# The last quarter of an attention layer in two halves, and a new instruction order behind it

**Trace summary.** One profiled execution on the slowest core, in us unless ns is written; L12 is line 12 of the kernel. 1 busy time (PEld: TensorE's weight loads), 2 busy tenths in 40 slices (PEclk: granted clock), 3 DMA queues, 4 the chain that ended last, 5 costly groups with the idle time before them and its releaser, 6 DMA issues.

```text
span 299.8 us, 7440 instructions; the slowest of 8 cores (290.3 to 299.8 us)
## 1 busy us (share of the span) xinstructions
PE 246.0 (82%) x2885; PEld 178.9 (60%) x2885; DVE 195.1 (65%) x595; ACT 158.1 (53%) x265; POOL 99.5 (33%) x105
## 2 busy tenths in 40 slices
PE   0276997909999788999988998677799999999993
PEld 0022534507676554557586986456588877878882
DVE  0013129607989989993574898799677745856874
ACT  1002225725899979997354654625365544545551
POOL 8000203513878879963160122002424000000010
PEclk9999999966999999995875799799859999999998
DMA  6999999999220100103004000000000000000000
GB/s 133 256 239 241 231 245 243 237 184 360 59 64 3 37 2 2 37 2 137 8 22 121 5 1 2 0 3 0 0 3 0 2 0 3 1 2 0 2 1 18
DMA packets 11538, 21.80 MB, mean 73 GB/s; under 512 B 7264, under 2 KB 8560, under 8 KB 10352
## 3 DMA queue, kind: packets, MB, share of 16 engines
q1 hardware_dynamic: 11216, 21.27, 28.9%
q10 hardware_dynamic: 288, 0.07, 0.1%
HBM read 19.88 MB, written 0.39 MB: 68 GB/s over the span
## 4 chain that ended last, share of the span: by engine, by line
PE 48%; DVE 19%; DMA 15%; issue 8%; ACT 4%; POOL 3%; SPq 1%; POOLq 0%; DVEq 0%; ACTq 0%
DMA IMAGES<-in_x 15%; PE PS L1332 11%; PE PS L1014 8%; PE PS L1321 6%; DVE BIG L959 3%; DVE HO L1375 2%; PE PS L789 2%; PE PS L442 2%; DVE XT L959 2%; DVE XO L1375 1%; PE PS L841 1%; PE PS L621 1%; ACT BIG L993 1%; DVE XS L492 1%; PE PS L1828 1%
## 5 line engine op out<-in xcount | busy, mean ns | idle before, releaser
L1332 PE MATMUL PS<-p_w,BIG 128*128 128x128 f32 x352 | 54.3, 288 | 3.3 <-DVE HO L1375 1.5
L1350 ACT ACTIVATE BIG<-PS,p_b 128x256 f32<-128x256 f32 x88 | 39.9, 474 | 25.0 <-PE PS L1321 16.4
L1332 PEld LDWEIGHTS PS<-p_w,BIG 128*128 128x128 f32 x352 | 45.7, 195 | 8.8 <-issue 4.8
L1321 PE MATMUL PS<-XS,WSPLIT 128*128 128x256 f32 x176 | 38.9, 333 | 1.1 <-DVE XS L492 0.7
L993 ACT ACTIVATE BIG<-BIG 128x1408 f32<-128x1408 f32 (+3 forms) x22 | 34.3, 1594 | 3.7 <-POOL BIG L959 2.0
L993 ACT ACTIVATE XT<-XT 128x1408 f32<-128x1408 f32 (+3 forms) x22 | 34.3, 1592 | 1.4 <-POOL XT L959 0.9
L959 POOL TENSOR_TENSOR BIG<-p_w,WORK 128x640 f32<-128x640 f32 (+3 forms) x20 | 29.6, 1496 | 7.8 <-PE PS L1014 6.3
L959 DVE TENSOR_TENSOR XT<-p_w,PS 128x1024 f32<-128x1024 f32 (+4 forms) x29 | 29.9, 1066 | 0.7 <-PE PS L1014 0.7
L1321 PEld LDWEIGHTS PS<-XS,WSPLIT 128*128 128x128 f32 x176 | 27.6, 211 | 3.8 <-DVE XS L492 1.4
L789 PE MATMUL PS<-IMAGES,p_rowmap 112*32 112x448 f32 x112 | 16.4, 718 | 16.4 <-DMA IMAGES<-in_x 16.4
L366 POOL TENSOR_TENSOR SMALL<-MV,HALFPOW 128x2 f32<-128x2 f32 x10 | 7.0, 700 | 57.6 <-DVE MV L355 57.6
(11 more groups left out here) (262 smaller groups left out, 418.1 us busy)
## 6 DMA issues: line engine op xcount, KB each, us to landing
IMAGES<-in_x SPq DMA_DIRECT2D x7, 1568.0 KB, 22.3
p_w<-in_w SPq DMA_DIRECT2D x2, 1024.0 KB, 5.7
XT<-in_x SPq DMA_DIRECT2D x1, 1568.0 KB, 28.0
p_w<-in_w SPq DMA_DIRECT2D x2, 544.0 KB, 5.5
LNB<-XA SPq DMA_DIRECT2D x32, 32.0 KB, 6.7
p_w<-in_w SPq DMA_DIRECT2D x3, 256.0 KB, 6.8
p_w<-in_w SPq DMA_DIRECT2D x1, 512.0 KB, 8.2
p_w<-in_w SPq DMA_DIRECT2D x1, 288.0 KB, 7.8
```

The source lines that it names most:

```text
L1321: ins = nc.tensor.matmul(PS[:, ZBANKS[k % 3], 0:2 * GC], w1_part(n, low, c), XS[:, g, :], start=low == 0, stop=low == 1)
L1332: ins = nc.tensor.matmul(PS[:, YBANKS[Y_OF[k] % 2], block(j, P)], HB[:, k % 3, block(TI * (j % 2) + j // 2, P)], down_weights(n, c), start ...
L1350: nc.scalar.activation(HB[:, k % 3, :], PS[:, ZBANKS[k % 3], 0:2 * GC], GELU[n], bias=w[f"b1_{n}"][:, c:c + 1]).then_inc(s_hact, 1)
```

**Old kernel.**

| what | value |
| --- | --- |
| time, median of 3 runs | 301.86 us |
| the profiled execution: time, span of its slowest core | 301.56 us, 299.8 us |
| spans of the 8 cores | 290.3 to 299.8 us |
| busy share of the span: PE, DVE, ACT, POOL | 82%, 65%, 53%, 33% |
| GpSimd, scaling of one quarter (L393, 128x512), each | 1.04 to 1.05 us |
| GpSimd, power of the last quarter (L343, 128x8), begun at 152.56 | 2.08 us |
| issue of the two reads of the own tokens, begun at 159.15 | 1.34 us |
| granted TensorE clock, 146 to 155, 155 to 164, 164 to 170, 170 to 178 us | 0.96, 0.50, 0.67, 1.00 |

**Computes.**

```python
h = _L0_tok_ref(x, L0_tok_W, L0_tok_b)                    # wavelet maps -> tokens
# attention: gate = sigmoid(u_i + q_t + c_t), scores = gate . w0, causal, scores @ emb
h = h + _L0_attn_ref(_layernorm(h), w1, w2, w3, b3, w0)
# experts of layer 0: routed by image, over all 64 images at once
logits = jnp.mean(x, axis=1) @ Wr + br                    # x = _layernorm(h)
routing_weights = softmax(logits)
expected_loads = routing_weights.sum(axis=0) * (N / B)
scale = where(expected_loads > capacity, capacity / expected_loads, 1.0)
routing_weights = softmax(routing_weights * scale)
top_w, top_i = top_k(routing_weights, 2)
h = h + _layer_norm(sum_e w_e * (gelu(x @ W1_e + b1_e) @ W2_e + b2_e) + x)
# then layers 1 to 3: attention and 8, 8 and 16 experts, each routed by token
```

**Modification.**

- The last quarter's attended tokens go to two banks, and its addition, square, variance, power, scaling and means are each done in two halves.
- The second quarter is scaled on VectorE instead of GpSimd.
- The core's own part of the last quarter is selected by two GpSimd passes (a multiplication and an addition) at the end of GpSimd's list, instead of one VectorE pass.
- The low part of layer 0's up weights is made in four subtractions of two chunks, the first in the attention part (`wd0`) and three (`first1` to `first3`) in the back, instead of one of eight chunks.
- The bias setup matmuls come in eight steps instead of four; the fillers (matmuls whose result nobody reads) change places and counts.
- All four BACK lists are ordered anew, and other banks follow from that.

```diff
-        BACK_PE = ("U0 U1 U2 base U3 U4 spread D0 D1 U5 a00:4 U6 D2 D3 a01:4 U7 a00:5 D4 D5 a01:5 D6 D7 U8 U9 U10 D8 D9 "
+        BACK_PE = ("U0 base U1 D0 U2 U3 spread U4 D1 a00:4 U5 U6 a01:4 D2 a00:5 D3 U7 D4 D5 a01:5 D6 D7 U8 U9 U10 D8 D9 "
...
-        BACK_ACT = ("G0 G1 G2 base spread G3 G4 a00:5 quarter0 G5 a01:5 G6 G7 quarter1 G8 G9 G10 G11 quarter2 G12 G13 "
+        BACK_ACT = ("G0 quarter0 quarter1 G1 base G2 spread G3 a00:5 a01:5 G4 G5 G6 G7 G8 G9 G10 G11 G12 G13 G14 a10:1 "
...
-        BACK_DVE = ("second split0 spread W0 W1 mix W2 W3 a00:6 split1 W4 W5 a01:6 W6 W7 f00:3 W8 f00:5 W9 W10 f00:7 W11 "
+        BACK_DVE = ("first1 first2 first3 spread W0 second W1 split0 W2 W3 a00:6 split1 W4 W5 a01:6 W6 W7 f00:3 W8 W9 "
...
-        BACK_POOL = ("eighth0 f00:2 f00:4 f01:2 f00:6 f01:4 f01:6 a10:8 a11:8 f10:4 eighth1 a20:1 eighth2 f11:4 eighth3 "
+        BACK_POOL = ("eighth0 f00:2 eighth1 f00:4 f00:6 f01:2 f01:4 f01:6 a10:8 a11:8 f10:4 a20:1 eighth2 f11:4 a21:1 "
...
@@ pooled_pe
             own_pe(pe, (NQ - 1,))
-            keep_busy(pe, 1, 6)
+            keep_busy(pe, 1, 2)
             pe.wait_ge(s_probs, 1)
...
-            keep_busy(pe, 1, 6)
+            keep_busy(pe, 1, 8)
...
@@ FRONT_PE, its end
-                    "G39 B2 G40 B3 G41 E0 O0 G42 A2 G43 S3 K3 T3 K2 A3 M1 O1 M2 O2 K6 M3")
+                    "G39 B5 G40 B6 G41 B7 O0 G42 A2 G43 S3 T3 E0 A3 M1 O1 K4 M2 O2 K4 M3")
@@ FRONT_ACT, its end
-                    "stk3 wa0 asq3 mean1 wa1 mean2 mean3")
+                    "stk3 wa0 asq3 asq4 mean1 wa1 mean2 mean3")
@@ FRONT_DVE, its end
-                    "d33 ared0 e35 d34 d35 d36 d37 d38 e39 own0 d39 d40 d41 stk2 hin1 d42 e43 d43 ared1 mask3 own1 hin2 "
-                    "stk3 ared2 own2 hin3 ared3 own3 biased0 aw0 asc3 wd0")
+                    "d33 ared0 e35 d34 d35 d36 d37 d38 e39 own0 d39 d40 d41 stk2 hin1 d42 e43 d43 own1 ared1 mask3 hin2 "
+                    "stk3 ared2 asc1 hin3 hin4 ared3 ared4 own2 ownmean0 asc3 biased0 aw0 asc4 wd0 ownmean1")
@@ FRONT_POOL, its end
-                    "p23 p24 p25 p26 p27 p28 p30 p31 p32 p33 p34 arstd0 p36 p37 p38 p40 p41 p42 arstd1 arstd2 arstd3")
+                    "p23 p24 p25 p26 p27 p28 p30 p31 p32 p33 p34 arstd0 p36 p37 p38 p40 p41 p42 arstd1 arstd2 arstd3 arstd4 own3")
...
         def scores_pe(pe, q):
+            b = ring.claim(pe, ("st", 0, q))
+            if q == NQ - 1:
+                pe.wait_ge(s_fill, 1)
+                keep_busy(pe, b, 4)
...
+        def half_rstd_pool(p, i):
+            S, n, j = halves(i)
+            p.wait_ge(S["var"], n)
+            nc.gpsimd.tensor_tensor(LNS[:, 3, first_of(i):first_of(i) + 4], LNS[:, 2, first_of(i):first_of(i) + 4], HALFPOW[:, 0:4], ALU.pow
+                                    ).then_inc(S["rstd"], 1)
...
+        def own_of_last_pool(p):
+            p.wait_ge(ln1_first["centred"], 1)
+            p.wait_ge(ln1["centred"], NQ)
+            p.wait_ge(own_h, NQ)
+            pool_chain.link(p, nc.gpsimd.tensor_tensor(OWN_PART, HQ[NQ - 1], w["own"][:, NQ - 1:NQ].unsqueeze(2).broadcast_to([P, 8, D]), ALU.mult))
+            nc.gpsimd.tensor_tensor(OWN_H, OWN_H, OWN_PART, ALU.add).then_inc(own_h, 1)
```

More of the change, by code:

```diff
@@ L150, in build @@
         BLOCKS = [(n, g) for n in range(4) for g in range(MG)]
-        BACK_PE = ("U0 U1 U2 base U3 U4 spread D0 D1 U5 a00:4 U6 D2 D3 a01:4 U7 a00:5 D4 D5 a01:5 D6 D7 U8 U9 U10 D8 D9 "
[11 rows of a table removed]
-        BACK_ACT = ("G0 G1 G2 base spread G3 G4 a00:5 quarter0 G5 a01:5 G6 G7 quarter1 G8 G9 G10 G11 quarter2 G12 G13 "
[6 rows of a table removed]
-        BACK_DVE = ("second split0 spread W0 W1 mix W2 W3 a00:6 split1 W4 W5 a01:6 W6 W7 f00:3 W8 f00:5 W9 W10 f00:7 W11 "
[8 rows of a table removed]
-        BACK_POOL = ("eighth0 f00:2 f00:4 f01:2 f00:6 f01:4 f01:6 a10:8 a11:8 f10:4 eighth1 a20:1 eighth2 f11:4 eighth3 "
-                    "a21:1 a20:11 eighth4 eighth5 a21:11 eighth6 eighth7 f20:4 a30:8 f21:4 f30:2 a31:8 f30:4 f31:2 f31:4")
+        BACK_PE = ("U0 base U1 D0 U2 U3 spread U4 D1 a00:4 U5 U6 a01:4 D2 a00:5 D3 U7 D4 D5 a01:5 D6 D7 U8 U9 U10 D8 D9 "
[11 rows of a table added]
+        BACK_ACT = ("G0 quarter0 quarter1 G1 base G2 spread G3 a00:5 a01:5 G4 G5 G6 G7 G8 G9 G10 G11 G12 G13 G14 a10:1 "
[6 rows of a table added]
+        BACK_DVE = ("first1 first2 first3 spread W0 second W1 split0 W2 W3 a00:6 split1 W4 W5 a01:6 W6 W7 f00:3 W8 W9 "
[8 rows of a table added]
+        BACK_POOL = ("eighth0 f00:2 eighth1 f00:4 f00:6 f01:2 f01:4 f01:6 a10:8 a11:8 f10:4 a20:1 eighth2 f11:4 a21:1 "
+                    "a20:11 eighth3 a21:11 eighth4 f20:4 eighth5 a30:8 eighth6 eighth7 f21:4 a31:8 f30:2 f31:2 f30:4 "
+                    "f31:4")
         BACK_BANKS = {("weights", 0): ((6,), (5,)), ("bias", 0): ((7,), (6,)), ("x", 1): ((5,), (7,)),
@@ L183, in build @@
                       ("p", 1): ((7,), (7,)), ("o", 1): ((5, 6), (5, 6)), ("tokens", 1): ((7,), (5,)),
[L184 to L187, removed]
[3 rows of a table removed]
-                      ("o", 3): ((7,), (5,)), ("tokens", 3): ((6,), (6,)), ("logits", 3): ((5, 6), (5, 6)),
+                      ("logits", 1): ((5, 6), (5, 6)), ("weights", 1): ((7,), (6,)), ("bias", 1): ((5,), (5,)),
+                      ("x", 2): ((7,), (5,)), ("k", 2): ((6, 7), (6, 7)), ("c", 2): ((5,), (6,)),
+                      ("w", 2): ((6,), (7,)), ("r", 2): ((7,), (5,)), ("o", 2): ((6, 7), (6, 7)),
+                      ("tokens", 2): ((5,), (7,)), ("logits", 2): ((5, 6), (5, 6)), ("weights", 2): ((5,), (7,)),
[3 rows of a table added]
+                      ("o", 3): ((5,), (5,)), ("tokens", 3): ((7,), (6,)), ("logits", 3): ((5, 6), (5, 6)),
                       ("weights", 3): ((7,), (7,)), ("bias", 3): ((6,), (5,))}
@@ L524, in split_experts_of_2_act, with split_weights_dve @@
                                      scale=w["lng"][:, e:e + 1]).then_inc(s_whigh, 1)
-        def split_weights_dve(v, n):
+        def split_weights_dve(v, n, first=0, count=None):
+            count = count or NCH[n]
             v.wait_ge(s_whigh, n + 1)
-            nc.vector.tensor_tensor(w1_part(n, 1, 0, NCH[n]), w[f"w1_{n}"][:, :], w1_part(n, 0, 0, NCH[n]).bitcast(F32), ALU.subtract
-                                    ).then_inc(s_wsplit, 1)
+            nc.vector.tensor_tensor(w1_part(n, 1, first, count), w[f"w1_{n}"][:, P * first:P * (first + count)],
+                                    w1_part(n, 0, first, count).bitcast(F32), ALU.subtract).then_inc(s_wsplit, 1)
         def split_expert_of_2(v, e):
@@ L619, in setup_b1_pe @@
                 pe.wait_ge(s_ss, NQ - 1)
-            for c in range(4 * part, 4 * part + 4):
+            for c in range(2 * part, 2 * part + 2):
                 ins = nc.tensor.matmul(PS[:, 0, c:c + 1], w["w1_2"][0:64, c * P:(c + 1) * P], w["lnb"][0:64, c // 2:c // 2 + 1],
                                        start=True, stop=True)
-            if part == 3:
+            if part == 7:
                 ins.then_inc(s_b1, 1)
@@ L632, in token_means_pe, with sum_own_means @@
             ins.then_inc(s_mean, 1)
-        def add_own_means(v):
+        def sum_own_means(v):
             masked = TABLE_MEANS[:, 0:32].rearrange("p (q s) -> p q s", q=NQ)
@@ L640, in add_own_means @@
             nc.vector.tensor_reduce(OWN_MEAN, TABLE_MEANS[:, 0:32].rearrange("p (q s) -> p s q", q=NQ), AX.X, ALU.add).then_inc(s_own_mean, 1)
+        def add_own_means(v):
             v.wait_ge(s_own_mean, 1)
-            v.wait_ge(own_h, NQ)
+            v.wait_ge(own_h, NQ - 1)
             nc.vector.scalar_tensor_tensor(out=OWN_H, in0=OWN_MEAN.unsqueeze(2).broadcast_to([P, 8, D]), scalar=1.0 / D, in1=OWN_H,
@@ L707, in build @@
         OWN_H = LNB[:, NJ:NJ + 8, :]
+        OWN_PART = SS
         OWN_ROWS = XM[:, 512:1024].rearrange("p (m e) -> p m e", e=D)
@@ L740, in build @@
                        "xm": (2, 5, 6, 7),
-                       "own": (4,)}
+                       "own": (4,),
+                       "half": (6,)}
         def steps(order):
@@ L837, in maps_copy, with tokens_pe @@
             copy(ZS[:, u // 2, :, :, i:i + 8], PS[:, b, 0:64].rearrange("p (h r n) -> p r h n", h=2, r=4)).then_inc(s_zs, 1)
-        def tokens_pe(bank, q, weights, stop):
+        def tokens_pe(bank, q, weights, stop, cols=512):
             for r in range(4):
-                ins = nc.tensor.matmul(PS[32 * r:32 * r + 32, bank, :], ZS[:, q, r, :, :].rearrange("p h i -> p (h i)"), weights,
+                ins = nc.tensor.matmul(PS[32 * r:32 * r + 32, bank, 0:cols], ZS[:, q, r, :, :].rearrange("p h i -> p (h i)"), weights,
                                        start=True, stop=stop, skip_group_check=not stop)
@@ L1020, in scores_pe @@
         def scores_pe(pe, q):
+            b = ring.claim(pe, ("st", 0, q))
+            if q == NQ - 1:
+                pe.wait_ge(s_fill, 1)
+                keep_busy(pe, b, 4)
             pe.wait_ge(*((s_ss, q + 1) if q < NQ - 1 else (s_ss_first, 1)))
```

(108 more changed lines are left out.)

**After the run.** The kernel now needs 2.0% more time.

| | before | changed |
| --- | --- | --- |
| time, median of 3 runs | 301.86 us (301.83 to 303.97) | 307.55 us (305.73 to 308.67) |
| ratio, 95% interval | | 1.0195 [1.0133, 1.0257] |
| profiled execution: time, span of its slowest core | 301.56, 299.8 us | 305.73, 304.0 us |

Measured again in four runs, among 13 runs of the kernel before with a median of 302.34 us, the changed kernel took 309.25 us, ratio 1.0203 [1.0037, 1.0368]. Ratios leave disturbed runs out and the medians of the experiments do not, so the two need not agree; some ratios rest on few runs (two of ten with the casts put back, three of ten with the casts on a semaphore of their own), and the profiled executions of three experiments (the casts put back, the own tokens on VectorE, the new front alone) were disturbed ones, of whose intervals only differences of 2 us and more are read.

A forecast was written before the change was run, and what follows sets the result against it. One chain across the engines was taken to bound the kernel: last quarter's attention, norm, token means, pooled routing, layer 0's experts. 301.9 + 3.3 + 1 - 1 = 305.2, predicted as 305.0 us, range 299.5 to 308.5.

The forecast's parts named there:

- The main cause: ScalarE, behind the experts' first activation, stands before two weight casts from 163.4 until the last weight load lands at 169.1.
- The dates of the chain: Own-token stores begin near 158.0, reads at 162.9; the last weight load is issued near 164.3 and lands near 169.1.
- +3.3 us at the fourth activation: In layer 0's experts, step 3, at 169.18 before, runs near 172.5: 3.3 us late.
- the clock: TensorE idles during ScalarE's stall and its clock, 0.50 in that stretch, may rise later: about 1 us more.
- the later stages: Behind the stall, the later stages and less casting there give about 1 us back.
- The front's gain: Before the experts, halved norm and means save about 1.2 us, fewer fillers 1.0; first activation near 163, not 165.20.
- slower by over 1%: Outcome for the whole kernel's time, given chance 0.50, against 0.36 for within 1% and 0.14 for faster by over 1%.
- The strongest way to the other side: Layer 0 has enough slack to take up the stall while the reordered back saves 2 us; the time is 300 us.

The follow-up runs named there:

- the casts put back: The changed kernel with only the two weight casts moved back to about their old places in ScalarE's list: 303.96 us, ratio 0.9907.
- the new front alone: The changed kernel's attention and pooled parts with the expert lists and banks of the kernel before: 303.91 us, ratio 1.004.

**Why the prediction was right, and where it was too small.**

**The main cause, as forecast and shown.** The forecast was that ScalarE, in its new order, would stand in front of two weight casts until the last weight load landed, about 5.7 us, and so keep the experts' next activation from TensorE. It stood for 5.4 to 6.8 us on all eight cores in the changed kernel's profile. With that wait alone removed, the casts waiting on the load they read and everything else as changed, the kernel took 303.63 us beside 303.20 for the kernel before (ratio 0.9992 [0.9938, 1.0046]), against ratios of 1.0195 and 1.0203 with it. The wait is the whole measured loss, about 6 us.

**Both halves are needed.** Moving the casts up in the kernel before cost nothing (303.44 us, ratio 1.0013 [0.9969, 1.0056]), since there the load had landed on seven of eight cores by the time ScalarE came to the casts. Leaving the casts up and bringing the load forward, by selecting the last quarter's own tokens on VectorE again, cost nothing either (303.03 us, ratio 0.9972 [0.9909, 1.0036]); the wait was then 0.2 to 3.4 us. The load was issued 3.5 to 4.0 us ahead of the first activation in the kernel before and 1.5 to 2.8 us behind it in the changed one: the casts became early and the load late in one change, and a shared semaphore tied the casts to a load whose data they do not read: what they read had been issued at 142.04 us on the slowest core and landed 5.1 us later. The Trainium skill, page "TensorE: Matmul & The Clock Gate", section "Architectural detail: the array is 16× 32×32, not 1× 128×128", states that ScalarE's queue is a strict FIFO; the trace agrees, as the activation behind the casts ran at 168.56 although TensorE had its input ready at 162.14, over 6 us sooner.

**The dates of the chain: too late, and in part lucky.** The forecast put the first activation near 163, the stores at 158.0, the load's issue at 164.3 and its landing at 169.1. On the slowest core they were 160.23, 156.46, 163.01 and 167.50, all 1.3 to 2.8 us sooner. The date of the stores does not follow from its own terms: 154.31 plus two GpSimd passes of 1.04 us is 156.4. With 156.4 the same steps end in a landing at 167.4, as measured, and in a wait of 4.0 us behind an activation at 163. On that core the wait was 6.8 us, since the activation too came 2.8 us sooner. So the chain of causes was right, and its length of 5.7 us came from two dates that were off to the same side.

**The mis-sized main term: +3.3 us at the fourth activation.** The activations are those of the experts, counted from the first of layer 0; all intervals from here on are means over the eight cores of one profiled execution. Counted from the 39th gate activation of the attention, the first expert activation came 2.7 us sooner than before, the step from there to the fourth took 9.1 us instead of 4.5, and so the fourth came 1.9 us late and not 3.3 (1.2 us in the second measurement). One part shows on the slowest core: the casts ended at 168.66 and the fourth activation began 1.2 us later, where the forecast had 2.2.

**The second mis-sized term: the clock.** The forecast allowed 1 us for a clock that rises late. From the 4th to the 16th activation the changed kernel took 14.7 us instead of 12.6: 2.1 us. The granted clock over these steps was 0.91 to 1.00 on the cores of the kernel before, 0.63 to 0.88 on those of the changed kernel, and 0.87 to 1.00 with the wait removed. Two cores of the changed kernel, 164 to 170 and 170 to 178 us (us, busy time of PE, PEld, DVE, ACT and POOL with counts, then the clock, DMA share, GB/s):

```profile
core 2: us, PE busy (x) PEld busy (x) DVE busy (x) ACT busy (x) POOL busy (x), PEclk, DMA share, GB/s
164.00:170.00 6.00, 4.07 (x18) 3.74 (x18) 2.13 (x8) 3.96 (x11) 1.82 (x3) 0.50 0.00 0
170.00:178.00 8.00, 8.00 (x34) 7.26 (x34) 4.51 (x21) 2.21 (x6) 0.30 (x1) 0.50 0.00 0
...
core 5: us, PE busy (x) PEld busy (x) DVE busy (x) ACT busy (x) POOL busy (x), PEclk, DMA share, GB/s
164.00:170.00 6.00, 1.10 (x6) 0.99 (x7) 0.22 (x2) 2.43 (x7) 2.51 (x4) 0.78 0.37 109
170.00:178.00 8.00, 8.00 (x35) 6.96 (x35) 4.69 (x17) 2.67 (x7) 0.04 (x1) 0.52 0.00 0
```

TensorE is busy in all 8 us after the wait and runs them at 0.50 and 0.52, the lower level of 1.2 GHz; with the wait removed the same steps took 12.4 us. The Trainium skill, page "TensorE: Matmul & The Clock Gate", section "What's actually happening", says that the throttled clock is the default and that activity releases it; that agrees with the rows of core 5, where an idle TensorE (1.10 us busy of 6) stands ahead of a slow stretch. On cores 0, 4 and 6, whose waits had ended by 160.3 us, the stretch from 170 to 178 us ran at 1.00. The price differs by core: these steps took 13.1 us at 0.88 on core 0 and 16.4 us at 0.63 on core 3, where they took 12.0 to 13.1 us on the cores of the kernel before.

**The failed step: the later stages were to give about 1 us back.** In sum they gave nothing. The joint between layers 0 and 1, from the 16th to the 17th activation, grew from 11.4 to 14.0 us, and everything behind it shrank from 107.2 to 105.4 us: 0.8 us lost instead of 1 gained. The slowest core of the kernel before, timeline, 191 to 195 us, and that of the changed kernel, 196 to 199 us:

```profile
191.57 1.42 PE L1321 MATMUL PS<-XS,WSPLIT 128*128 128x256 f32 x6
...
192.30 0.48 ACT L1350 ACTIVATE BIG<-PS,p_b 128x256 f32<-128x256 f32 x1
...
194.13 0.21 ACT L1513 ACTIVATE RV<-RV 128x2 f32<-128x2 f32 x1
```

```profile
196.21 0.77 PE L1408 MATMUL PS<-XS,WSPLIT 128*128 128x256 f32 x2
...
197.04 0.20 ACT L1600 ACTIVATE RV<-RV 128x2 f32<-128x2 f32 x1 [0.17 <-DVE RV L406]
197.26 1.28 ACT L512 ACT_TABLE_LOAD   x1
...
198.55 0.20 ACT L512 ACTIVATE TABLE<-HALFPOW 128x1 f32<-128x1 f32 x1
198.66 0.46 ACT L1437 ACTIVATE BIG<-PS,p_b 128x256 f32<-128x256 f32 x1
```

The new list places layer 1's first activation (the last row) behind the routing's tanh (L1600), which waits for VectorE, and a table load comes between them. In the kernel before it ran at 192.30, ahead of the tanh at 194.13 and with its table load done. The changed kernel's TensorE had the input ready at 196.98 (L1408), 1.7 us ahead of the activation. That is 1.7 of the 3.1 us by which the joint grew between these two cores; the rest was lost before TensorE began that input, 11.7 us behind the 16th activation instead of 10.3. All five executions profiled with the new expert lists have a mean of 14.0 to 14.4 us here; the three with the old lists, one of them with the new front, have 11.4 to 11.7, so the lists make the difference. That this one place in the list makes half of it was read from the rows and not tried.

**The front's gain came out about as forecast.** The forecast was about 2.2 us, the first activation near 163 instead of 165.20. From the end of the attention's last gate to the first activation the changed kernel took 19.0 us instead of 24.1, but its last five gate steps took 11.0 us instead of 8.6. That leaves a gain of 2.7 us in this execution, 1.9 us in the second measurement (10.6 and 20.2), and 2.2 us with the wait removed (10.0 and 20.5).

**The sum.** The forecast's terms were 3.3 us late at the fourth activation, 1 for the clock and 1 back: 301.9 + 3.3 + 1 - 1 = 305.2, given as 305.0 (299.5 to 308.5). Measured on the mean core they were 1.9, 2.1 and 0.8 lost: 4.7 us before the terms are rounded, in place of 3.3, with the first term too large, the second too small and the third of the wrong sign. Put another way, the step with the wait cost 4.6 us, the slow steps behind it 2.1 and the later stages 0.8, and the front gave 2.7 back. With the wait removed the same sum comes out 1.9 us under the kernel before, a gain that its times (303.63 beside 303.20 us) do not show. The time of the slowest core grew by 5.7 us to 307.55, inside the range, and slower by over 1%, which had the largest chance. The strongest way to the other side, that layer 0 takes up the stall while the back saves 2 us, did not happen: the step to the 4th activation grew by 4.6 us, the steps behind it grew too, and the 1.8 us saved behind the joint were less than the 2.6 lost in it.

**What to carry to other kernels.**

A reordered list can move a wait to where it hurts without touching it: for each instruction that moves forward, look up what its semaphore counts, and when the last of those transfers is issued in the new kernel, not in the old one. Let a semaphore count only what the waiter reads; here a semaphore of its own for one load was worth 2% and made the early casts free. A stall that empties TensorE can cost more than the stall: the step with the wait grew by 4.6 us here, and the twelve steps behind it by 2.1 us, run at a lower granted clock.

**What the runs showed that was not expected.**

- The last five gate steps of the attention took 10.0 to 12.5 us in all six profiled executions with the new front and 8.6 in both with the old one. In the new front TensorE has a two-matmul bias step of 0.60 us, with 0.41 us of issue ahead of its weight loads, between nearly every two of these gates. On the cores whose granted clock stayed at 1.00 the steps took 9.7 us with the new front, and 11.1 to 14.2 where it lay between 0.63 and 0.97; before, they took 8.6 us on every core, at 0.84 to 1.00. Neither cause was tried.
- The cores of one execution differ by more than the change: spans from 290.3 to 299.8 us before and 293.7 to 304.0 us after. The wait that cost 2% is plain in every core's timeline, where single times of the kernel before ran from 300.41 to 312.65 us on one chip.
